# The preparing block of a four-stage kernel is merged into the linear attention's block

**Profile.** One profiled execution on the slowest core, in us unless ns is written; L12 is line 12 of the kernel. 1 busy time (PEld: TensorE's weight loads), 2 busy tenths in 40 slices (PEclk: granted clock), 3 DMA queues, 4 the chain that ended last, 5 costly groups with the idle time before them and its releaser, 6 DMA issues. The chain is left out here.

```text
span 1603.1 us, 35806 instructions
## 1 busy us (share of the span) xinstructions
PE 1480.4 (92%) x11911; PEld 1322.3 (82%) x11911; DVE 1141.2 (71%) x2718; ACT 1046.4 (65%) x2153; POOL 555.2 (35%) x862
## 2 busy tenths in 40 slices
PE   3999999999999999999646999999997899999995
PEld 2999999999999999999545999999994466555562
DVE  3666666666666666666497999999974677777775
ACT  2878777877877787787435777777753344444441
POOL 1233323333332333333154444444433333333321
PEclk9999999999999999999856999999998999999997
DMA  9222213222221232221016767676755666667730
GB/s 209 60 58 77 73 42 77 77 56 59 77 72 43 77 77 54 61 77 39 13 58 213 237 199 244 200 243 203 239 146 142 145 163 156 158 166 182 175 91 9
DMA packets 79863, 190.18 MB, mean 119 GB/s; under 512 B 7347, under 2 KB 55819, under 8 KB 75819
## 3 DMA queue, kind: packets, MB, share of 16 engines
q1 hardware_dynamic: 70555, 174.43, 39.2%
q0 software_dynamic: 3552, 9.70, 3.1%
q10 hardware_dynamic: 5712, 5.51, 1.0%
HBM read 180.18 MB, written 9.44 MB: 118 GB/s over the span
## 5 line engine op out<-in xcount | busy, mean ns | idle before, releaser
L283 POOL TENSOR_TENSOR ctx_lo<-ctx_first,ctx_hi 125x512 fp32r<-125x512 f32 x192 | 232.9, 1213 | 538.6 <-ACT ctx_hi L446 538.6
L519 DVE TENSOR_TENSOR cT_lo<-ps_t,cT_hi 128x500 fp32r<-128x500 f32 x192 | 129.7, 675 | 149.0 <-ACT cT_hi L430 146.8
L50 PE MATMUL ps_k<-wk_hi,cT_hi 128*125 128x256 f32 x768 | 232.1, 302 | 2.0 <-DVE cT_lo L519 2.0
L50 PE MATMUL ps_g<-ctx_hi,fk_hi 125*128 125x258 f32 x768 | 218.2, 284 | 1.1 <-DVE fk_lo L532 1.1
L52 PE MATMUL ps_g<-ctx_hi,fk_lo 125*128 125x258 f32 x768 | 217.1, 283 | 0.0
L51 PE MATMUL ps_g<-ctx_lo,fk_hi 125*128 125x258 f32 x768 | 216.9, 282 | 0.0
L51 PE MATMUL ps_k<-wk_lo,cT_hi 128*125 128x256 f32 x768 | 216.6, 282 | 0.0
L52 PE MATMUL ps_k<-wk_hi,cT_lo 128*125 128x256 f32 x768 | 215.7, 281 | 0.0
L526 DVE SCALAR_TENSOR_TENSOR fk<-ps_k,ek 125x512 f32<-125x512 f32 x192 | 131.8, 686 | 62.9 <-ACT ek L438 62.9
L1032 POOL CAST wo_hi<-wo 128x256 fp32r<-128x256 f32 x231 | 109.7, 479 | 175.2 <-PE ps_h L52 175.1
L1148 ACT ACTIVATE ex_h<-ps_h,bias 128x256 f32<-128x256 f32 x231 | 109.9, 476 | 74.4 <-PE ps_h L52 68.6
(11 more groups left out here) (305 smaller groups left out, 4187.6 us busy)
## 6 DMA issues: line engine op xcount, KB each, us to landing
ctx_first<-in_ctx SPq DMA_DIRECT2D x32, 1344.0 KB
wi<-in_L_ffn_Wi SPq DMA_DIRECT2D x21, 1408.0 KB, 7.6
wo<-in_L_ffn_Wo SPq DMA_DIRECT2D x21, 1408.0 KB, 9.2
ctx_second<-in_ctx SPq DMA_DIRECT2D x24, 896.0 KB
c_ctx<-in_ctx SPq DMA_DIRECT2D x24, 896.0 KB
rows_out<-ex_y ACTq DMA_DIRECT2D x21, 256.0 KB, 7.5
ctx_first<-in_ctx SPq DMA_DIRECT2D x32, 156.0 KB
c_mask<-in_mask_BxS_bk SPq DMA_DIRECT2D x32, 93.8 KB, 6.8
```

What stands on the lines that cost most here:

```text
L50: nc.tensor.matmul(out, lhs[0], rhs[0], start=start, stop=False)
L283: nc.gpsimd.tensor_tensor(mem["ctx_lo"][:, j % 3, :, 0:D], rows(j), mem["ctx_hi"][:, j % 3, :, 0:D], ALU.subtract).then_inc(clo_done, 1)
L519: nc.vector.tensor_tensor(cT_lo[:, j % 2], t_view(j), cT_hi[:, j % 2], ALU.subtract).then_inc(lo_done, 1)
```

**Starting point.**

| | us |
|---|---|
| median of 3 runs (lowest to highest) | 1603.57 (1602.93 to 1610.49) |
| the profiled execution, its own time | 1604.84 |
| the profiled execution, its span | 1603.1 |
| TensorE busy in the span | 1480.4 (92%) |
| ScalarE / VectorE / GpSimd busy | 1046.4 (65%) / 1141.2 (71%) / 555.2 (35%) |

**Task.**

```python
x = x + linear_cross_attention(layernorm(x), ctx, Wq, Wg, bg, Wkv, Wo)   # x (32,56,256), ctx (32,1500,256), f32
x = x + mixture_of_experts(layernorm(x))                                 # 8 experts, top 2
x = x + softmax_attention(layernorm(x), ctx, mask)                       # the same ctx, masked
x = x + quantized_network(x, w1, w2, w3)

# the linear cross attention, 16 heads
q = feature(layernorm(x) @ Wq.T);  k, v = split(ctx @ Wkv.T);  k = feature(k)     # x+1 if x>0 else exp(x)
gate = sigmoid(layernorm(x) @ Wg.T + bg)
out  = ((q @ (k.T @ v)) / (q @ sum(k) + eps)) * gate @ Wo.T
```

**Change tried.**

`prepare` is gone; what it did stands in `linear_attention`, whose first pair (with its steps j = 0 to 11) is unrolled. The SyncE queue loads the first context in three parts and the key weight behind the first of them, then two more weights, the second context, x, the two last weights, the bias, and the weights of the last stage. TensorE turns the key weight between the first two context transposes and the other four after steps 1, 2 and 5 of the first pair, into PSUM banks that the stage uses later. ScalarE copies these a step later, and computes the root of the variances in step 7. VectorE takes the statistics of x in steps 4 to 7. The semaphores are cleared in the routing block. The arithmetic is the same.

```diff
+        W_AT = {1: (1,), 2: (2,), 5: (3, 4)}
+        STATS_AT = {4: range(0, 5), 5: range(5, 10), 6: range(10, NP)}
...
         @block.sync
         def _(sp):
...
+            for m in range(3):
+                c, done = slice(4 * m, 4 * m + 4), (first_part[0], first_part[1], ctx_loaded[0])[m]
+                sp.dma_start(ctx_in[0][0:DMA_ROWS, c, :], rows0[0:DMA_ROWS, c, :]).then_inc(done, 16)
+                sp.dma_start(ctx_in[0][DMA_ROWS:SP_, c, :], rows0[DMA_ROWS:SP_, c, :]).then_inc(done, 16)
+                if m == 0:
+                    load_weight(0)
+            load_weight(1)
+            load_weight(2)
+            load_batch(sp, ctx_in[1], dram["ctx_2048"][1], ctx_loaded[1])
+            sp.wait_ge(x_zeroed, 1)
+            xv = dram["x"].rearrange("(t h) l d -> h l t d", h=2)
+            for h in range(2):
+                sp.dma_start(mem["xs"][h * HALF:h * HALF + L, :], xv[h]).then_inc(x_loaded, 16)
+            load_weight(3)
+            load_weight(4)
...
             with sp.Fori(1, NP) as p:
                 for h in range(2):
                     done = p * JP + (h + 1) * NJ - JP
...
         @block.tensor
...
+            def turn_weight(i):
+                pe.wait_ge(w_loaded[i], 16)
+                if i >= 3:
+                    pe.wait_ge(w_copied, i - 2)
+                for k in range(DC):
+                    for c in range(DC):
+                        last = nc.tensor.transpose(w_view(i)[:, c, k * P:(k + 1) * P], w_nat[:, i, k, c * P:(c + 1) * P],
+                                                   mem["ident"][:, :])
+                last.then_inc(w_turned, 1)
...
                     key_sums(p, j)
+                    if first:
+                        for i in W_AT.get(j, ()):
+                            turn_weight(i)
...
-            for j in range(AHEAD_T):
-                transpose_context(0, j)
+            pe.wait_ge(ident_ready, 1)
+            transpose_context(0, 0)
+            turn_weight(0)
+            transpose_context(0, 1)
+            transpose_context(0, 2)
+            pe.wait_ge(ones_ready, 3)
             for j in range(AHEAD_K):
                 keys(0, j)
...
         @block.scalar
...
+            def copy_weight(i):
+                act.wait_ge(w_turned, i + 1)
+                nc.scalar.activation(W_DST[i][:, :, :], w_view(i), ACT.Copy).then_inc(w_copied, 1)
...
                 for j in range(JP):
+                    if first:
+                        for i in W_AT.get(j - 1, ()):
+                            copy_weight(i)
+                        if j == NJ + 1:
+                            act.wait_ge(stats_ready, 1)
+                            nc.scalar.activation(var_eps[:, :], var_eps[:, :], ACT.Sqrt).then_inc(root_ready, 1)
...
         @block.vector
...
             def body(p, first, last):
                 for j in range(JP):
+                    if first and j == NJ + 1:
+                        row_scales()
...
+                    if first and j in STATS_AT:
+                        row_statistics(STATS_AT[j])
...
+            dve.wait_ge(w_turned, 1)
+            nc.vector.tensor_copy(mem["wk_hi"][:, :, :], w_view(0)).then_inc(wk_high, 1)
+            dve.wait_ge(wk_high, 1)
+            nc.vector.tensor_tensor(mem["wk_lo"][:, :, :], w_view(0), mem["wk_hi"][:, :, :], ALU.subtract)
             context_low(0, 0)
             context_low(0, 1)
             feature(0, 0)
...
-            prepare(nc, mem, dram)
             linear_attention(nc, mem, dram)
```

More of the change, by code:

```diff
@@ L52, in split_matmul @@
     return nc.tensor.matmul(out, lhs[1], rhs[0], start=False, stop=stop)
[L55 to L170, removed]
-            dve.wait_ge(w_transposed, W_K + 1)
-            nc.vector.tensor_copy(mem["wk_hi"][:, :, :], ps_w[W_K % 2][:, :, :]).then_inc(wk_high, 1)
-            dve.wait_ge(wk_high, 1)
-            nc.vector.tensor_tensor(mem["wk_lo"][:, :, :], ps_w[W_K % 2][:, :, :], mem["wk_hi"][:, :, :],
-                                    ALU.subtract).then_inc(w_copied[W_K % 2], 1)
-            row_statistics(nc, dve, mem["xs"], bn, mem["mean_var"], stats_step, x_loaded, X_PARTS)
-            nc.vector.tensor_scalar(var_eps[:, :], mem["mean_var"][:, :, 1], LN_EPS, None, ALU.add).then_inc(stats_ready, 1)
-            dve.wait_ge(bg_loaded, 16)
-            nc.vector.tensor_scalar(mem["half_bg"][:, :], bg_in[:, :], 0.5, None, ALU.mult)
-            dve.wait_ge(root_ready, 1)
-            nc.vector.reciprocal(mem["rstd"][:, :], var_eps[:, :])
@@ L184, in row_statistics @@
[L184 to L189, removed]
-    dve.wait_ge(step, NP)
-    for t in range(NP):
-        last = nc.vector.bn_aggr(mean_var[:, t, :], bn[:, t, :])
-    last.then_inc(step, 1)
-    dve.wait_ge(step, NP + 1)
 def linear_attention(nc, mem, dram):
@@ L204, in pb @@
             return ctx.enter_context(nc.psum_tensor(name, shape, dt))
+        mem["spent"] = []
         def sem(name):
-            return ctx.enter_context(nc.semaphore(name))
+            mem["spent"].append(ctx.enter_context(nc.semaphore(name)))
+            return mem["spent"][-1]
+        W_SRC = [dram["L0_xattn_Wkv"][0:D], dram["L0_xattn_Wkv"][D:2 * D], dram["L0_xattn_Wq"], dram["L0_xattn_Wg"],
+                 dram["L0_xattn_Wo"]]
+        W_DST = [None, mem["wvT"], mem["wqT"], mem["wgT"], mem["woT"]]
+        W_AT = {1: (1,), 2: (2,), 5: (3, 4)}
+        STATS_AT = {4: range(0, 5), 5: range(5, 10), 6: range(10, NP)}
+        w_nat = sb("w_nat", [P, 5, DC, D])
+        bn = sb("bn", [P, NP, 6])
+        var_eps = sb("var_eps", [P, NP])
+        bg_in = sb("bg_in", [P, DC])
+        x_zeroed, x_loaded = sem("x_zeroed"), sem("x_loaded")
+        live_zeroed, slot_zeroed = sem("live_zeroed"), sem("slot_zeroed")
+        w_loaded = [sem(f"w_loaded{i}") for i in range(5)]
+        first_part = [sem(f"first_part{m}") for m in range(2)]
+        bg_loaded = sem("bg_loaded")
+        mask_steps, ident_ready, ones_ready = sem("mask_steps"), sem("ident_ready"), sem("ones_ready")
+        w_turned, w_copied = sem("w_turned"), sem("w_copied")
+        stats_step, stats_ready, root_ready = sem("stats_step"), sem("stats_ready"), sem("root_ready")
+        wk_high, w_zeroed, half_ready = sem("wk_high"), sem("w_zeroed"), sem("half_bg_ready")
+        FULL = F2 // P
         ctx_in = mem["ctx_first"]
@@ L239, in linear_attention, with w_view @@
         y_view = ps_y[:, :].rearrange("p (k n t) -> p k n t", k=DC, n=2)
+        def w_view(i):
+            if i == 0:
+                return ps_g[:, 0, :].rearrange("p (c d) -> p c d", c=DC)
+            return x_view if i % 2 == 1 else ps_y[:, :].rearrange("p (c d) -> p c d", c=DC)
         ctx_loaded = mem["first_loaded"]
         t_done, hi_done, lo_done = sem("ctxT_done"), sem("ctxT_hi_done"), sem("ctxT_lo_done")
-        k_done, e_done, m_done, f_done = sem("key_done"), sem("key_exp_done"), sem("key_min_done"), sem("key_feature_done")
+        k_done, e_done, m_done, f_done = sem("key_done"), sem("key_exp_done"), sem("key_relu_done"), sem("key_feature_done")
         fhi_done, flo_done = sem("key_hi_done"), sem("key_lo_done")
@@ L266, in over_pairs, with wait_context, load_weight @@
             body(NP - 1, False, True)
+        def wait_context(eng, p, j):
+            h = j // NJ
+            if isinstance(p, int) and p == 0 and h == 0:
+                if j in (0, 2):
+                    eng.wait_ge(first_part[j // 2], 32)
+                elif j == 4:
+                    eng.wait_ge(ctx_loaded[0], 32)
+            elif j % NJ == 0:
+                eng.wait_ge(ctx_loaded[h], p * 32 + 32)
         @block.sync
         def _(sp):
-            for s in mem["spent"]:
-                sp.sem_clear(s)
+            def load_weight(i):
+                sp.dma_start(w_nat[:, i], W_SRC[i].rearrange("(k p) d -> p k d", p=P)).then_inc(w_loaded[i], 16)
+            rows0 = dram["ctx_2048"][0].rearrange("(p c) d -> p c d", c=SC)
+            for m in range(3):
[13 more added lines that the diff above has]
+            load_weight(4)
+            with nc.allow_non_contiguous_dma(reason="256 words"):
+                sp.dma_start(bg_in[:, :], dram["L0_xattn_bg"].rearrange("(k p) -> p k", p=P)).then_inc(bg_loaded, 16)
+            for i, name in enumerate(("L1_ffn_w1", "L1_ffn_w2")):
+                sp.wait_ge(w_zeroed, i + 1)
+                v = mem["w_in"][i][:, :].rearrange("p (j d) -> p j d", d=D)
+                sp.dma_start(v[:, 0:FULL, :], dram[name][0:FULL * P].rearrange("(j p) d -> p j d", p=P)).then_inc(mem["w_loaded"], 16)
+                sp.dma_start(v[0:F2 - FULL * P, FULL, :], dram[name][FULL * P:F2]).then_inc(mem["w_loaded"], 16)
+            sp.dma_start(mem["w_in"][2][:, 0:DC * F2].rearrange("p (k h) -> p k h", k=DC),
+                         dram["L1_ffn_w3"].rearrange("(k p) h -> p k h", p=P)).then_inc(mem["w_loaded"], 16)
@@ L288, in body @@
                     row_low(p, j)
-            over_pairs(pool, body)
```

(80 more changed lines are left out.)

**Effect.** Change in run time: -1.3%.

| | before | after |
|---|---|---|
| median (lowest to highest), us | 1603.57 (1602.93 to 1610.49) | 1585.05 (1583.35 to 1586.25) |
| span of the profiled execution, us | 1603.1 | 1583.2 |
| first key matmul, us from the start | 33.44 | 9.94 |
| first load of the routing block (end of the linear attention) | 793.98 | 771.90 |

The ratio of the times is 0.9874, 95% interval 0.9846 to 0.9903: faster by 1.3% by the means, in which the slowest run before, 1610.49 us, weighs; by the medians it is 18.5 us, or 1.2%.

The account below looks back on a forecast made before the run. TensorE was taken to bound the linear attention: 24 us gained by the earlier start, less 4.5 us of transposes and some 3 us of stalls, mostly hidden; about 17 us won, so 1586.5 us, range 1580 to 1593.

Parts of the forecast that it names:

- TensorE bounds the stage, so an earlier start counts in full: Linear attention: from 55 us TensorE has no gap, 45.90 of 45.90 us; an earlier start shortens it while TensorE stays fed.
- First key matmul at about 9.5 us, 24 us gained: Start of linear attention: context and key weight land near 6 us, then transposes and splits; before, 33.44 us.
- The old block is held by the queue engine, blocked for 14.02 us: Old preparing block: issuing the last stage's weights blocks the queue engine; first context transpose starts only at 30.20 us.
- The sum: Whole kernel: 24 us gained less what is given back, mostly hidden; about 17 us won, 1586.5 us.
- Four weight transposes give back 1.1 us each: First pair, TensorE: four weight transposes added there cost 4.5 us in all.
- Some 3 us of stalls in the first pair: First pair: copies, statistics of x (some 6 us of VectorE) and the root between steps stall it some 3 us.
- x lands near 29 us, where it is first read; the next pair's context near 47: DMA loads: x lands about 29 us, near step 4; next pair's context, queued last, near 47, wanted after 50.
- 7.5 were set aside: First pair: 4.5 us for four weight transposes and some 3 us of stalls, given back from the gain.

**Why the prediction was right.**

**The main cause** is that TensorE begins the linear attention 23.5 us earlier (first key matmul at 9.94 us, before at 33.44), because the first context is loaded first and nothing of the preparation but the key weight stands before it. The two halves of the change need each other. With one block but the old order of loads the kernel took 0.9983 of the time before; with both contexts ahead of all else but two blocks 1.0034; with both changes 0.9874. In the first, TensorE waits 22.07 us for the context behind weights and x; in the second, the block's end waits for the statistics of x until 35.40 us. Other orders in two blocks weren't run. But with two blocks the weights, x and the first context all have to land before the first key matmul. They are 4.7 MB, about 22 us at the 208 GB/s of the kernel before (an estimate), where TensorE now starts on the context at 5.11 us.

The page "DMA: Bandwidth & Descriptors" of the Trainium skill, section "Queues, rings and completion order", says that each DMA engine takes the descriptors of a queue in ring order. These traces agree: the same first part of the context was usable at about 5 us when issued first, and at 22 us when issued behind the weights and x.

Step by step:

- *TensorE bounds the stage, so an earlier start counts in full.* Right. From the first key matmul to the end of the linear attention the old kernel took 760.5 us and the new one 762.0; three further kernels, run as experiments, took 760.0 to 761.8, wherever they started. The stage ends 22.1 us earlier, as the first load of the next stage shows, before and after:

```profile
793.98 0.37 SPq L687 DMA_DIRECT2D g_bc<-in_L_ffn_ln_g  x1
```

```profile
771.90 0.37 SPq L708 DMA_DIRECT2D g_bc<-in_L_ffn_ln_g  x1
```

- *First key matmul at about 9.5 us, 24 us gained.* Right: 9.94 us, 23.5 us gained. The first context was used from 5.11 us and the key weight from 5.97, where the prediction put both near 6; the transposes and splits took a little longer.
- *The old block is held by the queue engine, blocked for 14.02 us.* This step failed as told. With only the last stage's loads moved to the next block, the statistics ended at 24.3 us and the context landed at 26.6; the first key matmul came 3.55 us earlier, not the 14 us for which the queue was blocked, and the time fell by 0.13% (0.03 to 0.22). It was the last of three holds to end, at 29.1 us, and taking it away exposes the other two. The sum didn't rest on it.
- *Four weight transposes give back 1.1 us each.* Mis-sized. In the running pair two groups of four begin 0.44 us apart, and the next matmuls another 0.44 later, so four cost about 1.8 us. The 1.1 us came from a time when TensorE had just begun: there one matmul of the key weight took 421 ns, in the pair one of another weight 272 ns. The duration of a group also counts the tail, under which the next group already runs.
- *Some 3 us of stalls in the first pair.* Mis-sized: once the pipeline is full, 0.3 us, in one wait. VectorE has 5.5 us of statistics more and ScalarE four copies and a root. The program issues TensorE's transposes and key products two to three steps ahead of the sums that need them; that this hides the work is argued, and not tried.
- *Not in the prediction:* loading tables on ScalarE (the rows ACT_TABLE_LOAD). Before, the root ran in the preparing block, and the table for exp was loaded in the first step, just ahead of the exp that the first sum needs. The timeline of the kernel before:

```profile
37.00 1.28 ACT L438 ACT_TABLE_LOAD   x1
38.29 0.63 ACT L438 ACTIVATE ek<-ek 125x512 f32<-125x512 f32 x1
...
40.29 0.39 PE L50 MATMUL ps_k<-wk_hi,cT_hi 128*125 128x256 f32 x1 [1.98 <-DVE cT_lo L519]
```

and that of the kernel after:

```profile
0.78 1.28 ACT L488 ACT_TABLE_LOAD   x1 [0.78 <-PEq L1941]
...
15.44 0.38 PE L50 MATMUL ps_k<-wk_hi,cT_hi 128*125 128x256 f32 x1 [0.82 <-DVE cT_lo L506]
...
40.63 1.28 ACT L465 ACT_TABLE_LOAD   x1
43.75 0.22 ACT L465 ACTIVATE var_eps<-var_eps 128x16 f32<-128x16 f32 x1 [1.84 <-DVE var_eps L577]
...
45.95 1.28 ACT L412 ACT_TABLE_LOAD   x1
47.25 0.63 ACT L412 ACTIVATE ek<-ek 125x512 f32<-125x512 f32 x1
```

Now the exp table is loaded ahead, during the wait for the first context. The first sum of k.T @ ctx follows the first key matmul after 7.0 us (16.95 less 9.94) instead of 8.4 (41.82 less 33.44), and TensorE's wait on the way is 0.82 us instead of 1.98. The experiments agree: 7.1 us in the merged one with the old order of loads, where the table is also loaded ahead, 7.8 and 8.1 in the two with a preparing block. The two loads in step 7 lie where TensorE has work in hand. The page "ScalarE: Activation LUTs" of the Trainium skill, section "What ACT_TABLE_LOAD costs", gives about 1283 ns for the load and about 1380 ns of drain on top. The load agrees, at 1.28 us; the drain isn't seen here, since the instruction before the load ends at most 0.02 us ahead of it and exp starts 0.01 to 0.02 us after its end, in both kernels, and the measurement decides.
- *x lands near 29 us, where it is first read; the next pair's context near 47.* Right in effect: neither was waited for. The statistics began at 31.00 us without a wait, and from 42 to 45 us the DMA moved only 19 GB/s, so the context had landed by about 42, some 5 us earlier than predicted.
- *The sum.* Predicted 17 us won, 1586.5 us; measured 18.5, 1585.05. That the number came so close is in part luck, as two errors work against each other. The work put into the first pair costs the linear attention 1.4 us net (762.0 less 760.5) where 7.5 were set aside. That is 1.8 of transposes and 0.3 of stall, less 1.4 by the earlier table, and 0.7 that no wait accounts for. But of the 22.1 us with which the linear attention ends earlier, 19.9 are left at the end of the profiled executions.

Those 2.2 us are lost in the last stage, whose program is the same and which begins 22.2 us earlier (first mask load at 1186.16 us, before at 1208.33). Its first 28.5 us, by stretch as above, before:

```profile
1208.40:1236.90 28.50, 23.05 (x129) 14.37 (x130) 14.40 (x31) 12.69 (x20) 12.96 (x22) 0.84 0.65 151
```

after:

```profile
1186.30:1214.80 28.50, 23.21 (x114) 14.45 (x114) 13.45 (x29) 12.39 (x20) 13.00 (x22) 0.75 0.64 150
```

and in the merged kernel with the old order of loads:

```profile
1202.72:1231.20 28.48, 22.21 (x144) 14.48 (x144) 16.95 (x34) 12.84 (x21) 13.00 (x22) 0.95 0.68 162
```

The third number from the end is the granted clock of TensorE, a mean of its two levels: 0.84, 0.75, 0.95. The kernel after has done 114 matmuls in this stretch, the one before 129. From the stage's first mask load to the end these executions took 394.8, 397.0 and 392.9 us, in the order of the clock. In the two experiments that keep the preparing block, at 0.81, it was 396.4 and 396.0. TensorE comes into the stage from a stretch in which it was hardly busy (2.96 of 10.00 us just before, in both the kernel before and after). Each of these is one execution, and executions of one kernel differ by more than this: the third trace is of the fastest of ten runs of its kernel, which took 1597.3 to 1606.7 us. That the clock causes the difference is read from five traces, not tried. Whether the change shifts it on the average stays open.

**What to carry to other kernels.**

Ask what the engine that bounds the next stage needs for its first step, issue exactly that first, and move the rest to where it is first read. Don't expect the order of loads to pay while a block's end still waits for all of them, nor the merging to pay while the order is old: here merging alone took 0.17% off the time, the order alone added 0.34%, and both together took off 1.3%. When several holds end within a few microseconds of each other, taking away the last one is worth only the distance to the next.

**What the runs showed of the hardware.**

- The first 2.5 to 2.9 us of key matmuls start about 0.21 us apart and show 0.41 us each, and later ones start about 0.12 us apart and show 0.28 us, in the kernel before and in the one after; in the three experiments the slow stretch lasts 1.4 to 4.4 us. The profile gives a granted clock of 1.00, the higher level of 2.4 GHz, for both stretches, but the durations contradict it. In the routing stage of the kernel after, transposes of the same shape as the weights' (128x128, f32) take 421 ns each from 784.0 to 791.8 us, where the granted clock is 0.50, the lower level of 1.2 GHz, and 272 ns from 794.7 to 797.2 us, where it is 1.00. The key weight's transposes at 6 us take the same 421 ns, and the other weights' in the running pair the same 272. So by these durations TensorE begins the program at the lower level, and the 1.00 of its first microseconds is not to be relied on.
- The queue's engine blocks while issuing when many loads are under way: 14.02 us in one instruction before, 7.05 us in the longest after. With the last stage's loads issued later, from 25.75 us on, when some 5.2 of the 6.2 MB issued earlier had been moved, the same five took 0.39 to 0.69 us each.
